# Issuing bulk transfers of a norm behind its short loads, and starting tables and expert weights at other points

**Profile.** How to read it: one execution, slowest core, us unless ns; L and a number is a source line. 1 busy time by engine, 2 the same in 40 slices (tenths; PEclk the granted TensorE clock), 3 DMA queues, 4 the chain that set the end, 5 groups by cost and what they waited for, 6 DMA issues and landing times. The chain is left out here.

```text
span 3570.2 us, 42086 instructions
## 1 busy us (share of the span) xinstructions
PE 2719.4 (76%) x12559; PEld 1907.2 (53%) x12560; DVE 1673.9 (47%) x3338; ACT 944.2 (26%) x2087; POOL 246.1 (7%) x247
## 2 busy tenths in 40 slices
PE   5888849966999862998586499946859579998454
PEld 3555535455878642665263266644635367775442
DVE  6777642144888532343432722231133378884223
ACT  1222220112776610111101122211111247773100
POOL 0000000000000103111200000010010000000213
PEclk9999969987999875999697799958969789998576
DMA  7000050210000016996413120015340110000254
GB/s 255 13 0 0 0 167 0 56 41 28 14 21 18 15 32 182 308 324 227 115 29 119 37 58 12 1 43 174 105 113 13 41 34 22 21 15 8 67 177 116
DMA packets 133922, 269.43 MB, mean 75 GB/s; under 512 B 44950, under 2 KB 46182, under 8 KB 132539
## 3 DMA queue, kind: packets, MB, share of 16 engines
q1 hardware_dynamic: 52515, 112.94, 10.7%
q10 hardware_dynamic: 51928, 110.00, 10.1%
q0 software_dynamic: 29376, 45.16, 4.4%
HBM read 189.78 MB, written 73.05 MB: 74 GB/s over the span
## 5 line engine op out<-in xcount | busy, mean ns | idle before, releaser
L1040 DVE TENSOR_REDUCE mx<-ps 125x1 f32<-125x500 f32 (+1 forms) x480 | 273.9, 589 | 53.3 <-PE ps L810 37.3
L243 PE MATMUL ps<-onehot_src,onehot_dst 125*128 x1200 | 260.2, 357 | 41.1 <-DVE onehot_dst L219 15.2
L935 ACT ACTIVATE probs_hi<-ps 125x500 fp32r<-125x500 f32 (+1 forms) x480 | 255.9, 533 | 118.9 <-DVE probs_lo L992 80.4
L218 DVE TENSOR_SCALAR onehot_src<-iota,src_f 125x1250 f16 x400 | 218.2, 546 | 113.8 <-PE ps L243 101.2
L937 ACT ACTIVATE x<-ps 125x500 f32<-125x500 f32 (+1 forms) x480 | 259.1, 540 | 0.0
L992 DVE TENSOR_TENSOR probs_lo<-x,probs_hi 125x1250 fp32r<-125x1250 f32 x160 | 241.7, 1510 | 33.4 <-ACT x L937 33.3
L1525 DVE COPY yb<-ps 78x512 f32<-78x512 f32 (+1 forms) x100 | 68.3, 688 | 346.8 <-PE ps L1460 216.9
L1460 PE MATMUL ps<-w2s,hT 128*78 128x512 f32 (+1 forms) x480 | 218.3, 601 | 1.7 <-ACT hT L1485 1.5
L243 PEld LDWEIGHTS ps<-onehot_src,onehot_dst 125*128 x1200 | 122.0, 103 | 172.8 <-issue 117.8
L810 PE MATMUL ps<-K_hi_lo,Q_hi_twice 128*125 128x500 f32 (+1 forms) x480 | 179.5, 380 | 23.1 <-DVE mx L1040 18.0
L1440 PE MATMUL ps<-ident,xb 78*128 78x78 f32 (+1 forms) x400 | 50.1, 265 | 190.2 <-DMA xb<-buf 161.7
(11 more groups left out here) (346 smaller groups left out, 4878.3 us busy)
## 6 DMA issues: line engine op xcount, KB each, us to landing
room<-in_L_ffn_w_p ACTq DMA_DIRECT2D x72, 512.0 KB, 6.2
w2s<-in_L_ffn_w ACTq DMA_DIRECT2D x72, 512.0 KB, 7.0
buf<-zeros SPq DMA_DIRECT2D x37, 512.0 KB
G<-c_spill ACTq DMA_DIRECT2D x2, 5859.4 KB
xb<-buf SPq DMA_DIRECT2D x64, 156.0 KB
yb<-yb POOLq DMA_DIRECT2D x64, 156.0 KB, 6.7
xb<-buf SPq DMA_DIRECT2D x36, 250.0 KB
tv<-in_L_ffn_tv_W_p SPq DMA_DIRECT2D x2, 4096.0 KB
```

Source lines behind the costliest of these rows:

```text
L218: v.tensor_scalar(ohs[:, slot, :].rearrange("p o n -> p (o n)"), io16[:, 0:N], sF[:, bass.ds(tile, 1)], None, ALU.is_equal)
L243: mm_ = pe.matmul(ps[:, 3 * half + c, 0:cn], ohd[:, slot, :].rearrange("p o n -> p (o n)"), ohs[:, slot, c0:c0 + cn].rearrange("p o n -> p ...
L935: act.activation(PH[:, t % 2, c0:c0 + cn], ps[0:P, ST + n, 0:cn], ACT.Exp, scale=SCALE).then_inc(p_hi, 1)
L1040: v.tensor_reduce(mx[:, t, n:n + 1], ps[0:P, SQ + cc % 2, 0:cn], AX.X, ALU.max)\
```

**Timings so far.**

| | before |
|---|---|
| median time | 3571.27 us |
| the profiled execution's own time | 3571.92 us |
| its span | 3570.2 us |
| TensorE matmul busy | 2719.4 us (76%) |
| VectorE busy | 1673.9 us (47%) |
| ScalarE busy | 944.2 us (26%) |
| GpSimd busy | 246.1 us (7%) |
| moved by DMA | 269.43 MB, mean 75 GB/s |

**Computes.**

```python
x = x + L0_gnn(_layernorm(x), edge_index, ...)   # SAGE, twice: (count matrix @ u) / degree + x @ Wr
x = x + L0_ffn(_layernorm(x), ...)               # attention, then 64 experts, top 2, capacity
x = x + L1_gnn(_layernorm(x), w, b, edge_index, edge_weight)
x = x + L1_ffn(_layernorm(x), ...)               # a gate over 8 task vectors merges the weights
x = x + L2_gnn(_layernorm(x), ...)               # three layers with batch norm
x = x + L2_ffn(_layernorm(x), ...)               # 8 experts, top 1
x = x + L3_gnn(_layernorm(x), ...)
x = x + L3_ffn(_layernorm(x), ...)               # attention, then 8 experts, top 2
```

**Patch.** The `later` transfers of a norm are issued by ScalarE after its square root and after the `beside` loads have landed. The count matrix is stored in the first graph layer's norm, as a `later` transfer, instead of at the end of `finish_graph`. In `l1_ffn` the tables (8 MB of task vectors, and small ones) are no longer loaded beside the norm but beside the gate's first product. In `experts` the loads of the first three ring places are issued at once; before, only the first was, and the others when the scatter had landed.

```diff
@@ norm_rows @@
             @block.scalar
             def _(act):
+                act.wait_ge(var_ready, 1)
+                act.activation(sd[:, :], sd[:, :], ACT.Sqrt).then_inc(std_ready, 1)
+                if later:
+                    act.wait_ge(loaded, 16 * len(beside))
                 for dst, src, done in later:
                     act.dma_start(dst, src).then_inc(done, 16)
-                act.wait_ge(var_ready, 1)
-                act.activation(sd[:, :], sd[:, :], ACT.Sqrt).then_inc(std_ready, 1)
                 if xT is not None:
                     copy_transposed(act, k, xT, transposed, copied, affine)
@@ experts @@
-                weights(0, 0)
-                act.wait_ge(put_done, 16 * r.topk * T)
-                for g in range(1, RING - 1):
+                for g in range(RING - 1):
                     weights(0, g)
@@ l0_gnn @@
-        norm_rows(nc, k, x, x, hT, beside=weights(0))
+        norm_rows(nc, k, x, x, hT, beside=weights(0),
+                  later=[(to, what, c_out) for to, what in in_two(rowtiles(c_spill), G[:, :, :].bitcast(fp32))])
@@ l1_ffn @@
             norm_rows(nc, k, x, xn, xT, have_stats=True, beside=[
-                         (gw[:, :, :], kchunks(a["L1_ffn_gfc1_wT"])), (gb[:, :], a["L1_ffn_gfc1_b_c"]),
-                         (g2w[:, :, :], kchunks(a["L1_ffn_gfc2_wT"])),
+                         (gw[:, :, :], kchunks(a["L1_ffn_gfc1_wT"])), (gb[:, :], a["L1_ffn_gfc1_b_c"])])
+            tables = [   (g2w[:, :, :], kchunks(a["L1_ffn_gfc2_wT"])),
...
                          (tv1[:, :, :], a["L1_ffn_tv_W1_p"]), (tv2[:, :, :], a["L1_ffn_tv_W2_p"]),
...
-                         (rows3[:, 1, :], row(a["L1_ffn_ln_g"])), (rows3[:, 2, :], row(a["L1_ffn_ln_b"]))])
+                         (rows3[:, 1, :], row(a["L1_ffn_ln_g"])), (rows3[:, 2, :], row(a["L1_ffn_ln_b"]))]
 
             columns_product(nc, k, [(gw, xT, C)], C, lambda act, m, ch, n, psum:
                             act.activation(gh[:, (3 * m + n) % 4, 0:ch[1]], psum, ACT.Relu, bias=gb[:, m:m + 1],
-                                           accum_out=ghs[:, m, n:n + 1]), reuse=4)
+                                           accum_out=ghs[:, m, n:n + 1]), reuse=4, beside=tables)
@@ finish_graph @@
                     spill_rows(sp, rowtiles(w_spill)[:, t0:t0 + PIECE], W[:, t0:t0 + PIECE], spilled)
-                spill_rows(sp, rowtiles(c_spill), CT[:, :, :].bitcast(fp32), c_out)
                 sp.wait_ge(spilled, 32 * (T // PIECE))
```

More of the change, by code:

```diff
@@ L1640, in row_terms, with l0_gnn @@
     return [(lhsT[:, c, P * i:P * i + P], rhs[:, c, :]) for lhsT, rhs, n in terms for c in range(n)]
-def l0_gnn(nc, k, a, x, G, c_out):
+def l0_gnn(nc, k, a, x, G, c_spill, c_out):
     with ExitStack() as ctx:
@@ L2176, in _, with finish_graph @@
                 s.did(v.tensor_tensor(x[:, :, :], x[:, :, :], xn[:, :, :], ALU.add))
-def finish_graph(nc, k, CT, WT, W, w_spill, c_spill, c_out):
+def finish_graph(nc, k, CT, WT, W, w_spill):
     with ExitStack() as ctx:
@@ L2314, in program @@
             W = c2.enter_context(nc.sbuf_tensor("W", [P, T, N], fp32))
-            finish_graph(nc, k, CT, WT, W, w_spill, c_spill, c_out)
+            finish_graph(nc, k, CT, WT, W, w_spill)
         k.clear_semaphores(nc)
-        l0_gnn(nc, k, a, x, CT, c_out)
+        l0_gnn(nc, k, a, x, CT, c_spill, c_out)
         counts.close()
```

**Estimate beforehand.** The kernel was taken as a chain of stages with barriers, time being won only where a transfer holds one. Terms summed to 73 us; a little off for contention gave 3502 us, range 3478 to 3530.

**After the run.** Change in run time: -2.2%.

The changed kernel takes 3490.14 us (median, 3484.91 to 3493.22 in 4 runs) against 3571.15 us for the kernel before beside it: a ratio of 0.9778, 95% interval 0.9759 to 0.9796. It is 81 us faster. The profiled execution has a span of 3491.5 us where the one of before had 3570.2 us.

The account below looks back on a forecast made before the run.

Parts of the forecast that it names:

- the terms for the mixtures: Three expert mixtures: loading weights during the scatter frees row loads but slows the scatter; 6, 6 and 9 us, an estimate.
- The main cause: Norms whose small loads wait behind bulk traffic: 15 us first graph norm, 19 us gated mixture, 13 us both transformer norms.
- the first graph norm: First graph norm: TensorE stood idle 21.65 us until weights landed behind the count-matrix store; gain counted as 15 us.
- the two transformer norms: Transformer norms: VectorE stood idle 6.56 and 7.39 us behind the store of x; gain counted as 13 us for both.
- the tables: Gated mixture: TensorE idle 20.78 us behind 8 MB of tables, which fit under the 36.16 us product; 19 us gain.
- A barrier that nothing holds: Stage barriers: one that nothing holds costs well under 1 us.
- Graph layers: Norms loading the count matrix: it arrives later, ten row tiles wait, most gain goes back; 3 us last, 2 us middle.
- The rival of the prediction: Weights starve three scatters by some 20 us each, count matrix loses 10 us in two graph stages: 3604 us; slower 0.02.

**Why the prediction was right, and where it missed.**

The prediction was 3502 us (3478 to 3530); the kernel took 3490.14 us. It summed 73 us of gain, and 81 were measured. The total came close in part by luck: the terms for the mixtures were too large by 13.9 us, and the norms, the tables and TensorE's clock gave more than was counted.

**The main cause, as forecast.** Most of the time came out of stages whose closing barrier waited for short loads that stood behind bulk transfers. With ScalarE issuing the bulk transfers of each norm first again, and nothing else changed, the kernel took 3538.72 us, and TensorE stood idle 20.25 us before the first graph product, where the changed kernel has 2.60 us. With only the tables of the gated mixture loaded beside its norm again it took 3512.07 us, and TensorE stood idle 21.61 us before the gate's product, where the changed kernel has 1.27 us. With only the expert weights held back again until the scatter had landed it took 3504.11 us, so most of the gain does not need them. By the medians these losses add up to 48.6 + 21.9 + 14.0 = 84.5 us, about the whole 81 us, but the near match is no proof: by the profiled executions they add up to 36.3 + 16.1 + 0.3 = 52.7 us, since the runs of one kernel spread over up to 25 us and stages that no edit touches differ by up to 5 us between executions.

**Norms and tables: right mechanism, too small a size.** Forecast were 15 us for the first graph norm, 13 for the two transformer norms and 19 for the tables; the traces show 18.6, 14.6 and 19.7. The first was undersized because I let ScalarE's issue of the store delay its copies: it took 3.50 us, and the product still started 2.60 us after the transposes. A barrier that nothing holds was put at well under 1 us; VectorE's idle time there is now 0.32 us, TensorE's 1.16 to 2.60 us, which in the first graph norm ran until ScalarE's last copy ended, 0.3 us before the product. Some 5 us more came from TensorE's clock, which the sum did not have: after an idle time of 1.27 us and not 20.78 us, the gate's product was granted full clock from its start, and the first products of the first and the middle graph layer gained 1.5 us each.

**Graph layers: right that the gain goes back, and why.** Forecast were 3 us in the last and 2 in the middle layer; measured were 3.7 and 2.7 us. In the last one TensorE began 16.5 us sooner and lost most of it to a new wait: VectorE waited 21.53 us for the count matrix at its second row tile, and the other tiles queued up behind it in order. With that wait moved to the last row tile, the second product began 38.1 us after the first and not 49.3, and the kernel took 3480.92 us. The matrix's late landing alone would not have cost the gain; the place of the wait in VectorE's program did.

**Mixtures: the step that failed.** The prediction counted 6 us each for the 64-expert and the single-choice mixture and 9 us for the last, "an estimate", on the ground that loading expert weights during the scatter frees the loads of the scattered rows behind it, though it slows the scatter. Measured to the last product's end were -2.4, 0.0 and 9.5 us. What was mis-sized is the slowing of the scatter: in the single-choice mixture it lasted 31 us and not 21, because scatter and weights together filled the DMA engines (busy share 0.96), and the row loads won back only what the scatter had lost. The same 11 MB passed before the first product in either order. Only in the last mixture did the early weights fit: they are 4.2 MB there (8.4 MB in the other two), its scatter lasts 41 us and alone leaves the DMA engines idle 43% of the time, and it was slowed by 0.2 us. In the 64-expert mixture the first product came 1.9 us sooner and the loop behind it took 4.4 us longer. In the four kernels with early weights that loop took 275.2 to 279.1 us, in the two without 271.1 and 272.4; but the end came 327.5 to 330.3 us after routing in all six, although the first product came anywhere between 49.4 and 57.3 us after it. So an earlier start was not carried to the end there; what sets that end is open.

**The rival of the prediction.** It was that starved scatters would cost 20 us in each mixture, and the later count matrix 10 us in each of two graph layers. Scatters were slowed by 4.3, 10.5 and 0.2 us, none of which reached the end with more than 2.4 us, and both graph layers gained.

**What to carry to other kernels.**

Where a stage ends with a barrier, look at which transfer lands last and who needs it: a short load that the next stage needs goes ahead, and a bulk transfer is issued once it has landed, whichever engine issues it. Before moving a bulk load later, find the first instruction that waits for it, and put that wait as late in the engine's program as its data allow, since everything behind it on that engine waits too. Before prefetching under a transfer, look at the DMA engines' idle share in that stretch: where the two together filled them, in the single-choice mixture, the prefetch only changed which of two transfers was late. Idle share alone did not suffice either: the 64-expert mixture's scatter left the DMA engines idle a third of the time, its first product came sooner, and its end did not.

**What the runs showed of the hardware.**

The first products ran at a higher clock after a short idle time. These are windows of 6 us at the start of the gate's product, first the kernel before, then the kernel after (the figure behind the engines' times is the granted clock):

```profile
1913.00:1919.00 6.00, 5.96 (x9) 2.75 (x10) 0.00 (x0) 0.00 (x0) 0.00 (x0) 0.60 0.01 1
```

```profile
1865.00:1871.00 6.00, 6.00 (x15) 2.78 (x16) 0.00 (x0) 0.77 (x2) 0.00 (x0) 1.00 0.74 256
```

Before, TensorE had been idle 20.78 us and was granted 0.60 on average, mostly its lower level of 1.2 GHz: 9 matmuls in 6 us. After, it had been idle 1.27 us and kept the full 2.4 GHz: 15 matmuls. From the start of the product to the gate's mean on VectorE it took 34.78 us (1899.74 - 1864.96) where it had taken 37.12 (1950.16 - 1913.04), so 2.3 us beside the 19.5 us of idle time. Steps of 1.5 to 2.4 us follow the shortened idle times of the first, middle and last graph layer too (granted 0.74, 0.73 and 0.59 in the first 6 us before, 1.00 after), 5.5 us in all, of which the 2.4 us of the last layer were lost in its new wait. The Trainium skill, "TensorE: Matmul & The Clock Gate", section "Part 1: The HAM clock gate", says that the throttled state is the default and that activity releases it; 0.60 after the long idle time and 1.00 after the short one agree.

A short idle time did not always keep the clock. These are windows at the start of the first graph product, first the kernel after, where TensorE had been idle 2.60 us, then the kernel that in the last graph layer waits for the count matrix before its last row tile, where it had been idle 2.82 us:

```profile
497.00:503.00 6.00, 5.31 (x13) 2.45 (x14) 0.69 (x1) 0.98 (x3) 0.00 (x0) 1.00 0.92 203
```

```profile
499.28:505.28 6.00, 6.00 (x10) 2.52 (x11) 0.00 (x0) 0.60 (x1) 0.00 (x0) 0.72 0.93 205
```

In the second, the product's first 40 matmuls took 1.7 us longer. Nor do equal idle times give equal clocks: the first transformer's attention began after 5.2 us of idle time in all six kernels, was granted 0.50 in its first 6 us and took 362.5 to 362.7 us in these two, and was granted 0.58 to 0.59 and took 357.9 to 358.1 us in the other four. Why is open.

Two queues do not share evenly. With the store of the count matrix on one queue and weights on the other, the store moved 4.16 MB and the weights 1.98 MB in the same 22 us, in 831 packets of 5.0 KB and 986 of 2.0 KB on average.
